# Nine extra 128 by 128 products per batch on TensorE, in the routing stage of an attention, recurrence and mixture-of-experts kernel

### Which function is being tuned?

```python
# reference, cut
x = x + softmax_attention(layernorm(x))
xn = layernorm(x)
c_final = scan(step, c0, xn)
h = tanh(einsum('tbi,oi->tbo', xn, wo) + c_final @ uo.T + bo)
x = x + h

q, k, v = split_heads(layernorm(x) @ w_qkv.T)            # 16 heads of 8
q, k = rope(q), rope(k)
q_feat, k_feat = elu(q * scale) + 1.0, elu(k) + 1.0
kv = einsum('bhtd,bhtv->bhdv', k_feat, v)
denom = maximum(einsum('bhtd,bhd->bht', q_feat, k_feat.sum(axis=2)), 1e-06)
x = x + (einsum('bhtd,bhdv->bhtv', q_feat, kv) / denom[..., None]) @ w_out.T

xt = layernorm(x)
w, idx = top_k(softmax(xt @ Wr + br), 2)                 # 16 experts
w = w / sum(w)
comb = scatter(idx, w)
x = x + xt + sum_over_experts(comb * (gelu(xt @ W1 + b1) @ W2 + b2))
```

### Which lines change?

A helper issues products of the identity with the 128 by 128 matrix `Wout2` into columns of a PSUM bank that nothing reads. Three are issued ahead of the wait for `on3T`, three ahead of the wait for `xn3T`, and three after the wait for `x2_s`, ahead of the two products into `p_h`. The waits that free the bank (`x3_s`, `t_s`, `v3_s`) now stand ahead of the added products; the waits for the operands stand behind them.

```diff
+            def keep_clock(spare, count):
+
+                for _ in range(count):
+                    pe.matmul(spare, ident[:, :], w["Wout2"][:, :], start=True, stop=True)
+
...
                 if active(n, 3):
                     b = n - 3
-                    pe.wait_ge(onT3_s.sem, onT3_s.at(b))
                     if x3_s.due(b - 1):
                         pe.wait_ge(x3_s.sem, x3_s.at(b - 1))
+                    keep_clock(p_u[:, S:S + P], 3)
+                    pe.wait_ge(onT3_s.sem, onT3_s.at(b))
                     for i in range(TT):
                         mm = pe.matmul(p_u[:, i * P:(i + 1) * P], on3T[:, i * P:(i + 1) * P], w["Wout2"][:, :], start=True, stop=True)
                     mm.then_inc(u_p.sem, 1)
                 if active(n, 1):
                     b = n - 1
-                    pe.wait_ge(x3T_s.sem, x3T_s.at(b))
                     if t_s.due(b - 1):
                         pe.wait_ge(t_s.sem, t_s.at(b - 1))
                     if v3_s.due(b - 1):
                         pe.wait_ge(v3_s.sem, v3_s.at(b - 1))
+                    keep_clock(p_qkv[:, Z2:Z2 + P], 3)
+                    pe.wait_ge(x3T_s.sem, x3T_s.at(b))
                     pe.matmul(p_qkv[:, 0:Z2], xn3T[o][:, 0:P], w["Wqkv2"][:, :], start=True, stop=True)
...
                     pe.wait_ge(x2_s.sem, x2_s.at(n))
+                    keep_clock(p_h[:, S:S + P], 3)
                     pe.matmul(p_h[:, 0:S], w["wo"][:, :], XN2T[:, n + 1, :], start=True, stop=False)
                     pe.matmul(p_h[:, 0:S], uoh[:, :], state[:, :], start=False, stop=True).then_inc(z_p.sem, 1)
```

### Where does the old version spend its time?

One profiled execution on the slowest core, in us unless ns is written; L12 is line 12 of the kernel. 1 busy time (PEld: TensorE's weight loads), 2 busy tenths in 40 slices (PEclk: granted clock), 3 DMA queues, 4 the chain that ended last, 5 costly groups with the idle time before them and its releaser, 6 DMA issues. The chain is left out here.

```text
span 730.2 us, 15466 instructions
## 1 busy us (share of the span) xinstructions
PE 518.6 (71%) x4146; PEld 351.7 (48%) x4146; DVE 455.3 (62%) x1410; ACT 351.2 (48%) x764; POOL 388.3 (53%) x674
## 2 busy tenths in 40 slices
PE   1358899999999998965667767676621868766730
PEld 0124555555555554543345445454411868765720
DVE  3477888887888886223788787888652344343315
ACT  1017777777777777721345544444310444343410
POOL 4455677777677652232116555455561456655643
PEclk9999999999999999965887888778555999999975
DMA  5735444443443330003300000000003322222218
GB/s 156 175 76 124 107 109 103 105 106 90 110 109 93 91 90 5 4 1 121 115 1 30 24 22 26 18 29 20 26 30 95 82 67 78 75 71 67 57 59 295
DMA packets 63692, 55.92 MB, mean 77 GB/s; under 512 B 8445, under 2 KB 56210, under 8 KB 63634
## 3 DMA queue, kind: packets, MB, share of 16 engines
q1 hardware_dynamic: 57586, 46.03, 24.4%
q0 software_dynamic: 4608, 8.47, 3.5%
q10 hardware_dynamic: 1440, 0.73, 0.4%
HBM read 30.53 MB, written 25.71 MB: 77 GB/s over the span
## 5 line engine op out<-in xcount | busy, mean ns | idle before, releaser
L419 DVE TENSOR_REDUCE negmax<-p_dve 128x4 f32<-128x1024 f32 x128 | 156.0, 1220 | 48.0 <-PE p_dve L609 46.1
L512 ACT ACTIVATE probs<-p_exp 128x1024 f32<-128x1024 f32 x128 | 130.8, 1022 | 28.5 <-PE p_exp L586 28.0
L1561 POOL DMA_INDIRECT back<-y,rows x80 | 82.5, 1031 | 73.2 <-DVE y L1623 52.7
L1015 POOL DMA_INDIRECT disp<-pay,pos x64 | 63.8, 997 | 59.8 <-DVE pos L1121 32.8
L600 PE MATMUL p_out<-probs,V 128*32 128x256 f32 x1024 | 69.1, 387 | 0.0
L1672 PE MATMUL p_hid<-xT,own 128*128 128x128 f32 x320 | 47.9, 298 | 27.9 <-DVE own_b L1616 11.5
L1623 DVE TENSOR_TENSOR y<-p_y,rows 128x256 f32<-128x256 f32 x40 | 16.9, 422 | 81.6 <-PE p_y L1685 65.5
L609 PE MATMUL p_dve<-KS,QS 61*128 61x256 bf16 x512 | 52.6, 287 | 17.5 <-DVE negmax L419 13.4
L1645 ACT ACTIVATE hid<-p_hid,own 128x128 f32<-128x128 f32 x160 | 45.7, 373 | 32.4 <-PE p_hid L1672 18.0
L1672 PEld LDWEIGHTS p_hid<-xT,own 128*128 128x128 f32 x320 | 42.8, 208 | 31.4 <-DVE own_b L1616 14.7
L586 PE MATMUL p_exp<-QS,KS 64*128 64x256 bf16 x512 | 50.8, 277 | 8.6 <-ACT probs L512 4.7
(11 more groups left out here) (234 smaller groups left out, 1272.9 us busy)
## 6 DMA issues: line engine op xcount, KB each, us to landing
scratch<-part SPq DMA_DIRECT2D x32, 192.0 KB, 2.1
KS<-scratch SPq DMA_DIRECT2D x32, 192.0 KB, 3.4
QS<-scratch SPq DMA_DIRECT2D x32, 192.0 KB, 4.5
rows<-disp SPq DMA_DIRECT2D x80, 65.0 KB
scratch<-part SPq DMA_DIRECT2D x32, 128.0 KB, 1.9
yb<-back SPq DMA_DIRECT2D x8, 512.0 KB, 6.5
expert<-in_W_dram SPq DMA_DIRECT2D x1, 2064.0 KB, 8.9
scratch<-part SPq DMA_DIRECT2D x32, 64.0 KB, 1.9
```

Source lines behind the costliest of these rows:

```text
L419: dve.tensor_reduce(negmax[q][:, i, :, 2 * hp:2 * hp + 2], p_dve[buf][:, :].rearrange("p (v w k) -> p v w k", v=HALF, k=S), AX.X, ALU.max, ...
L512: act.activation(probs[s % 4][:, :, :, :].rearrange("p v w q -> p (v w q)"), p_exp[:, :], ACT.Exp)\
L1015: pool.indirect_dma_start(out=disp, out_offset=bass.IndirectOffsetOnAxis(ap=pos[o][:, i, k:k + 1], axis=0), in_=pay[o][:, k, i, :], in_off ...
L1561: pool.indirect_dma_start(out=back, out_offset=bass.IndirectOffsetOnAxis(ap=rows[r][:, h, D + 1:ROW].bitcast(U32), axis=0), in_=y[r][:, h, :],
```

### How long did it take before?

| quantity | value |
|---|---|
| time, median of 3 executions | 727.99 us (726.52 to 729.6) |
| the profiled execution's own time | 731.92 us |
| its span | 730.2 us |
| mean granted TensorE clock over the span | 0.873 |
| busy: TensorE products | 518.6 us (71%) |
| busy: VectorE | 455.3 us (62%) |
| busy: ScalarE | 351.2 us (48%) |
| busy: GpSimd | 388.3 us (53%) |

### What happened to the run time?

Slower: a run takes 0.98% more time than it did.

The changed kernel takes 738.21 us (median of 15; 729.88 to 743.47), the kernel before 729.51 us beside it (median of 15). The ratio is 1.0098, with a 95% interval of 1.0067 to 1.013, which is 7.1 us slower (4.9 to 9.5). The ratio leaves out the four slow executions of the changed kernel, so the loss is smaller than the 8.7 us between the two medians. The prediction was 746 us, 18 us slower, with a range from 734 to 757: the time lies inside the range, and the loss is 0.4 of the one that was forecast.

The account below looks back on a forecast made before the run. VectorE and TensorE in turn were taken to close each batch's loop of about 11.1 us. The delay of p_u, 1.1 us by 16 batches, gave 18 us slower: 746 us, from 734 to 757.

Parts of the forecast that it names:

- Which engine closes the loop: VectorE and TensorE in turn; VectorE already waits for p_u, 5.6 us in nine batches, so its delay is exposed.
- What three products cost at the lower clock: Ahead of p_u, TensorE has no idle time: three products delay it 1.3 us, or 1.1 us where the clock returns.
- The clock behind the wait: Behind the wait for sel the clock drops to 1.2 GHz; no added product stands in that idle stretch.
- What three products cost at the full clock: One 128 by 128 product costs 0.22 us; three before p_u take 0.65 us if the clock holds.
- The products ahead of `p_qkv` and `p_h`: Before p_qkv 0.65 to 1.3 us, mostly covered; before p_h 0.65 us, inside TensorE's 0.70 us wait for qfT.
- The other side: Activity holds 2.4 GHz through the sel wait: transposes and p_u save 1.2 us, near 722 us; one chance in twelve.

### Why the prediction had the direction right and the size wrong

**The cause.** The kernel became 7.1 us slower (ratio 1.0098) because three of the nine products stand right ahead of `p_u`, for which VectorE already waits, and delay it. Without those three, the other six kept, the kernel took 727.83 us, a ratio of 1.0 to the kernel before (0.9977 to 1.0024). The loss is no larger because with the six others TensorE stays at 2.4 GHz behind six of fourteen waits for `sel`, where the kernel before was at 1.2 GHz behind every one. With the three ahead of `p_u` alone the clock fell every time, and the kernel was 12.6 us slower (ratio 1.0172). The same three products thus cost 12.6 us where the clock is held behind no wait, 7.1 us where it is held behind about half of them (the six others alone cost nothing), and about 4 us where it is held behind nearly all (added to a kernel with nine products inside the wait for `sel`). The two ends lie clearly apart; the middle one does not lie clearly apart from either.

**Which engine closes the loop: right.** The prediction had VectorE waiting for `p_u`, with no slack to cover a delay. With the three products ahead of `p_u` alone VectorE read `p_u` 0.95 us later in each batch; fourteen times that is 13.3 us, and the stretch from the first to the last wait for `sel` grew by 11.2 us.

**What three products cost at the lower clock: nearly right, by a wrong reading.** 1.1 us was said, 0.95 us was measured. The prediction had TensorE without idle time ahead of `p_u`, as it is in the one batch that it read. In the kernel before TensorE was idle there in eight of fourteen batches, 0.26 us in the mean of all, for ScalarE's copy `on3T`; the products' own 1.20 us less this 0.26 give the delay. Taken by sixteen batches 1.1 us gave 18 us, where the three alone cost 12.6 us over the kernel: only fourteen reads of `p_u` follow a wait for `sel`, each was 0.95 us late in the mean, and not all of that reached the end.

**The clock behind the wait: the step that failed.** The prediction reckoned with a clock that falls in every batch as before, because no product stands in the idle stretch of more than 2 us, and gave a held clock one chance in twelve in full and "somewhat more" in part, at no value in its sum. In the changed kernel it held in six of fourteen batches, once behind an idle stretch of 2.34 us. In those batches `p_u` was read 2.1 to 2.9 us behind the wait for `sel`, elsewhere 2.6 to 4.5 us; the mean moved from 2.61 us before to 2.93 us. That is 0.32 us a batch where 1.1 was said, 4.5 us over fourteen. With the clock falling in all fourteen, as the prediction had it, the same three products gave 0.95 us a batch. Products need not stand in the idle stretch to keep the clock through it. The Trainium skill, "TensorE: Matmul & The Clock Gate", Part 1, What's actually happening, says that "the default state is throttled, and activity releases the throttle". The counts agree in the main: no batch in fourteen at full clock before, six with the nine products spread, fourteen with the nine inside the wait. But the count does not follow the number of products alone: it is none with the three ahead of `p_u`, two with the three ahead of `p_h`, and seven with the six, one more than with all nine.

The counts of batches come from one trace of each kernel. The mean granted clock over the span, which is on record for every execution, orders the kernels in much the same way: 0.861 to 0.887 before, 0.877 to 0.881 with the three ahead of `p_u` alone, 0.880 to 0.894 with the three ahead of `p_h` alone, 0.884 to 0.916 with all nine spread, 0.889 to 0.904 with the six, 0.911 to 0.931 with the nine inside the wait. That the time still lies inside the range from 734 to 757 us comes from the range's width, and not from a clock that fell every time.

**What three products cost at the full clock: right as their own time, twice too high as a delay.** 0.65 us was said, and the three take 0.67 us from their first weight load to that of `p_u`. With nine products inside the wait, so that the clock held, adding the three ahead of `p_u` cost 0.30 us in the batch shown: at full clock TensorE idled 0.33 us ahead of `p_u` while ScalarE's copy was under way, and the products fill that.

**The products ahead of `p_qkv` and `p_h`: free was right in sum, for another reason.** The prediction had them covered by slack. The six together held the clock in seven of fourteen batches when they ran without the other three, which shortened VectorE's wait for `p_h` from 5.2 to 2.2 us; the waits ahead of the readers of `p_qkv` and `p_kvo` grew from 0.7 to 3.6 us. The time stayed the same. With the three ahead of `p_h` alone these waits came to 0.6 us and the kernel was 3.9 us faster (ratio 0.9947, 0.992 to 0.9974), so those ahead of `p_qkv` are the likelier ones to take it back; they were not run alone. That the three ahead of `p_h` fit into the 0.70 us in which TensorE waits for `qfT` was read from one batch. From 400 to 500 us in the kernel before, that is the longest of six such waits in nine batches:

```profile
PE p_kvo L1453 <- ACT qfT L1349: 3.3, 6, 0.7
```

**The other side.** 722 us was given for a clock that never falls. That number does not come out of the prediction's own terms: 1.2 us saved less 0.65 us spent, by sixteen batches, is 8.8 us, which gives 719 us. In the changed kernel the clock did fall. With all nine products moved into the wait for `sel` it held behind all fourteen, and the kernel took 725.35 us, 6.0 us below the kernel before.

**What stays open.** Of the 6.8 us between the two profiled executions 4.7 lie in the routing stage. The part behind it is 2.1 us longer, and the same part ranges from 177.0 to 184.0 us over eight traces in which its code is the same, so that this difference can't be put down to the change. Which of the spread products hold the clock in a given batch was not settled either: behind idle stretches of similar length it held at times and fell at others. Nor is it shown where the whole 3.9 us of the kernel with the three ahead of `p_h` alone come from, since it reads `p_u` as late as the kernel before (2.62 us).

### What carries over to other kernels?

Work that is added to keep TensorE's clock up belongs into the wait itself: in this kernel nine products there gained 0.8%, the same nine ahead of needed work lost 1.0%. Before pricing added work on TensorE, read the granted clock behind each wait, and give the case in which part of the batches change their clock a value in the sum, not only a chance. What added products cost is their own time less the idle time that TensorE already has at that place, so read that idle time in every batch and not in one. Here three products cost 0.95 us a batch at the lower clock (1.20 less 0.26) and 0.30 us at the full one, less than half: their own time fell to 0.69 us, and the idle time ahead of `p_u` rose to 0.44 us, since TensorE then waits longer for another engine's copy.

### What did the runs show of the hardware?

- The clock fell behind waits as short as 1.38 us in the kernel before, and held behind waits of 2.42 and 2.60 us with three products ahead of `p_h`. The length of the idle stretch alone does not tell which it will be.
- 25 empty instructions in a row on TensorE's queue left one record in each batch and no delay (`p_u` read at 2.60 us, 2.61 without them), so here they made no dead time.
